# The fixed order of work on four engines, laid out anew, in an eight-core transformer kernel

## The edit

Only `TURNS` changes: the same beats, on the same engines, in another order. At the start VectorE does the first sum of squares (`a.red.0.0`) and the copy `b.hxb` ahead of `a.cos.0.0.0` and of `w.tab.1`; the warm products are spread differently, and TensorE gets `b.qk.0.0.1` and `a.v.0.0` ahead of `b.qk.0.0.0`. On VectorE two weight splits come ahead of `a.h2.0.0`, and the rest of them in another order. On GpSimd `w.bqs`, which waits for the load `small`, comes ahead of `w.band`, and the two loads `w.load_w2` move from the second half into the layers. The rest of the tables is reordered in the same way, to the last beat. The counters' values are worked out from the tables by `places`.

```diff
--- before.py
+++ after.py
@@ -51,67 +51,67 @@
     "PE": """
-        b.warm.0 b.warm.1 b.warm.2 b.warm.3 a.turn_x a.qk.0.0.0 a.qk.0.0.1 b.warm.4 b.warm.5 b.warm.6 b.turn_x a.qk.0.1.0 a.qk.0.1.1 b.qk.0.0.0 b.qk.0.0.1
-        a.v.0.0 b.warm.7 b.fw_q b.warm.8 a.turn_c.0.0.1 b.warm.9 a.v.0.1 b.warm.10 a.turn_c.0.0.0 a.turn_s.0.0.1 b.warm.11 a.turn_s.0.0.0 a.turn_c.0.1.1
-        a.turn_s.0.1.1 a.turn_c.0.1.0 b.warm.12 a.turn_s.0.1.0 a.sim.0.0 a.sim.0.1 b.qk.0.1.1 b.v.0.0 b.warm.13 b.qk.0.1.0 b.turn_c.0.0.1 b.turn_c.0.0.0
-        b.turn_s.0.0.1 b.turn_s.0.0.0 b.v.0.1 b.sim.0.0 a.turn_p.0.0.1 b.turn_c.0.1.0 b.turn_s.0.1.0 a.turn_p.0.0.0 a.turn_p.0.1.1 a.pv.0.0 a.turn_p.0.1.0
...
-        a.out.5 b.out.5 a.out.6 a.turn_w.1 b.up.6.0 a.up.7.1 a.up.7.0 b.up.7.0 a.attend b.turn_w.0 b.out.6 b.turn_w.1 b.up.7.1 b.attend a.attend_out a.out.7
-        b.attend_out b.out.7
+        b.warm.0 a.turn_x b.warm.1 b.warm.2 a.qk.0.0.1 a.qk.0.0.0 b.warm.3 a.qk.0.1.0 b.turn_x b.warm.4 b.warm.5 a.qk.0.1.1 b.warm.6 b.qk.0.0.1 b.warm.7
+        b.warm.8 a.v.0.0 b.warm.9 b.qk.0.0.0 b.warm.10 b.warm.11 b.fw_q a.turn_c.0.0.0 a.turn_s.0.0.0 a.v.0.1 b.warm.12 a.turn_c.0.0.1 b.warm.13
+        a.turn_c.0.1.1 a.turn_c.0.1.0 a.turn_s.0.1.1 a.turn_s.0.1.0 a.turn_s.0.0.1 b.qk.0.1.0 a.sim.0.0 a.sim.0.1 b.qk.0.1.1 b.v.0.0 b.turn_c.0.0.1
+        b.turn_s.0.0.1 b.turn_c.0.0.0 b.turn_s.0.0.0 b.v.0.1 b.sim.0.0 a.turn_p.0.0.0 a.turn_p.0.1.1 a.turn_p.0.0.1 b.turn_c.0.1.0 b.turn_s.0.1.0 a.pv.0.0
+        b.turn_c.0.1.1 b.turn_s.0.1.1 a.turn_p.0.1.0 b.sim.0.1 a.pv.0.1 a.fw_turn.0 a.wo.0.0 a.wo.0.1 b.turn_p.0.0.0 b.turn_p.0.0.1 a.ln.0.0 a.fw_up.0
...
+        b.out.3 b.up.5.0 b.up.5.1 b.out.4 a.turn_w.0 b.up.6.0 b.up.6.1 a.up.7.0 b.out.5 a.out.6 b.turn_w.0 a.turn_w.1 a.up.7.1 b.turn_w.1 b.up.7.1 b.up.7.0
+        b.attend a.attend b.out.6 a.attend_out a.out.7 b.attend_out b.out.7
     """,
     "DVE": """
-        a.momx a.xn a.hxb b.momx b.xn w.tab.0 w.tab.1 a.cos.0.0.0 a.red.0.0 b.hxb a.sin.0.0.0 a.unit.0.0 a.cos.0.1.0 a.red.0.1 a.cos.0.0.1 a.sin.0.1.0
-        a.unit.0.1 a.sin.0.0.1 a.sin.0.1.1 a.cos.0.1.1 b.fw_norm b.red.0.0 a.max.0.0.1 a.max.0.0.0 b.sin.0.0.0 b.cos.0.0.0 b.unit.0.0 a.max.0.1.1 b.sin.0.0.1
-        b.cos.0.0.1 b.red.0.1 b.cos.0.1.0 b.sin.0.1.0 a.scale.0.0.1 a.max.0.1.0 a.scale.0.0.0 b.unit.0.1 a.scale.0.1.1 b.max.0.0.1 a.scale.0.1.0 b.cos.0.1.1
-        b.sin.0.1.1 b.max.0.0.0 b.scale.0.0.1 b.fw_unit b.max.0.1.0 b.scale.0.0.0 a.h2.0.0 b.max.0.1.1 a.lnm.0.0 a.h2.0.1 b.scale.0.1.0 a.nrm.0.0 a.lnm.0.1
-        w.split_up.2 b.scale.0.1.1 b.h2.0.0 a.nrm.0.1 a.fw_act.0 a.product.0.0.2 w.split_up.6 a.res.0 w.split_up.5 b.lnm.0.0 w.split_up.0 b.fw_act.0
...
+        a.momx a.xn a.hxb b.momx b.xn w.tab.0 a.red.0.0 b.hxb a.cos.0.0.0 w.tab.1 a.sin.0.0.0 a.cos.0.1.0 a.red.0.1 a.unit.0.0 a.sin.0.1.0 a.unit.0.1
+        a.cos.0.0.1 a.cos.0.1.1 a.sin.0.1.1 a.sin.0.0.1 b.red.0.0 b.fw_norm a.max.0.0.0 b.cos.0.0.0 b.unit.0.0 b.sin.0.0.0 a.max.0.1.1 b.sin.0.0.1 b.cos.0.0.1
+        a.max.0.0.1 b.red.0.1 b.cos.0.1.0 b.sin.0.1.0 a.max.0.1.0 a.scale.0.0.1 a.scale.0.0.0 a.scale.0.1.1 b.unit.0.1 b.max.0.0.1 b.cos.0.1.1 a.scale.0.1.0
+        b.sin.0.1.1 b.max.0.0.0 w.split_up.7 b.fw_unit b.max.0.1.0 w.split_up.0 b.scale.0.0.0 b.scale.0.0.1 a.h2.0.0 b.max.0.1.1 a.lnm.0.0 a.h2.0.1
+        b.scale.0.1.0 a.lnm.0.1 a.nrm.0.0 b.scale.0.1.1 a.nrm.0.1 b.h2.0.0 w.split_up.3 a.fw_act.0 w.split_up.1 b.lnm.0.0 a.product.0.0.2 w.split_up.5 a.res.0
...
     """,
     "Activation": """
-        a.hx a.sq.0.0.0 a.xt a.sq.0.0.1 b.hx a.rs.0.0 a.sq.0.1.0 b.xt a.sq.0.1.1 a.rs.0.1 a.v.0.0 b.fw_sq a.v.0.1 b.sq.0.0.1 b.sq.0.0.0 a.tq.0.0.1 a.tq.0.0.0
-        a.tq.0.1.0 a.tq.0.1.1 b.fw_rs b.rs.0.0 a.exp.0.0.1 b.sq.0.1.1 a.exp.0.0.0 b.sq.0.1.0 b.v.0.0 a.exp.0.1.1 b.rs.0.1 b.tq.0.0.1 b.tq.0.0.0 b.v.0.1
-        a.exp.0.1.0 a.pc.0.0.1 b.tq.0.1.0 a.pc.0.0.0 a.pc.0.1.1 b.exp.0.0.1 a.pc.0.1.0 b.tq.0.1.1 a.oc.0.0 b.exp.0.0.0 a.oc.0.1 b.pc.0.0.1 a.fw_turn.0
...
+        a.hx a.sq.0.0.1 a.xt a.sq.0.0.0 b.hx b.xt a.sq.0.1.1 a.sq.0.1.0 a.rs.0.0 b.sq.0.0.1 a.v.0.0 a.rs.0.1 b.fw_sq a.tq.0.0.0 a.v.0.1 b.sq.0.0.0 a.tq.0.0.1
+        b.rs.0.0 b.sq.0.1.0 a.tq.0.1.0 a.tq.0.1.1 b.fw_rs a.exp.0.0.0 b.sq.0.1.1 a.exp.0.1.1 b.v.0.0 a.exp.0.0.1 b.rs.0.1 b.tq.0.0.1 b.tq.0.0.0 a.exp.0.1.0
+        b.v.0.1 a.pc.0.0.0 a.pc.0.1.1 a.pc.0.0.1 b.exp.0.0.1 b.tq.0.1.0 b.tq.0.1.1 a.pc.0.1.0 a.oc.0.0 b.exp.0.0.0 a.oc.0.1 a.fw_turn.0 b.exp.0.1.0 b.pc.0.0.0
...
     """,
     "Pool": """
-        a.rsx b.rsx w.band a.lnr.0.0 a.lnr.0.1 w.bqs b.lnr.0.0 b.lnr.0.1 a.lnr.1.0 a.lnr.1.1 b.lnr.1.0 b.lnr.1.1 a.rsy.0 a.rsy.1 w.load_w2.0 b.rsy.1 b.rsy.0
-        b.cm.1 a.cm.1 w.load_w2.1 b.cm.0 a.cm.0
+        a.rsx b.rsx w.bqs w.band a.lnr.0.0 a.lnr.0.1 b.lnr.0.0 w.load_w2.0 b.lnr.0.1 a.lnr.1.0 w.load_w2.1 a.lnr.1.1 b.lnr.1.0 b.lnr.1.1 a.rsy.0 a.rsy.1
+        b.rsy.0 b.rsy.1 b.cm.0 a.cm.0 a.cm.1 b.cm.1
     """,
```

More of the change, by code:

```diff
@@ L58 @@
[L58 to L69, removed]
@@ L70 @@
-        a.up.0.0 b.x1.0 a.turn_comb a.up.1.1 a.up.1.0 b.y.1 a.out.0 b.y.0 a.expert_bias a.up.2.1 a.up.2.0 b.project b.project_g a.out.1 b.scores.0 b.project_v
-        a.up.3.0 b.up.0.0 b.scores.1 b.turn_comb a.up.3.1 b.up.0.1 a.out.2 b.expert_bias a.up.4.1 b.up.1.1 b.up.1.0 a.up.4.0 b.out.0 b.up.2.1 b.up.2.0 b.out.1
-        a.up.5.1 b.up.3.1 a.out.3 b.out.2 b.up.3.0 a.up.5.0 b.up.4.1 b.up.4.0 b.out.3 b.up.5.1 a.out.4 b.up.6.1 a.up.6.0 a.up.6.1 b.out.4 b.up.5.0 a.turn_w.0
-        a.out.5 b.out.5 a.out.6 a.turn_w.1 b.up.6.0 a.up.7.1 a.up.7.0 b.up.7.0 a.attend b.turn_w.0 b.out.6 b.turn_w.1 b.up.7.1 b.attend a.attend_out a.out.7
@@ new lines @@
+        b.turn_c.0.1.1 b.turn_s.0.1.1 a.turn_p.0.1.0 b.sim.0.1 a.pv.0.1 a.fw_turn.0 a.wo.0.0 a.wo.0.1 b.turn_p.0.0.0 b.turn_p.0.0.1 a.ln.0.0 a.fw_up.0
+        b.pv.0.0 a.ln.0.1 b.fw_turn.0 b.turn_p.0.1.0 a.hn.0.0 b.wo.0.0 a.gate.0.0.2 b.turn_p.0.1.1 a.hn.0.1 b.ln.0.0 b.fw_up.0 a.gate.0.1.2 a.gate.0.1.0
+        a.fw_down.0 a.gate.0.1.1 b.pv.0.1 a.gate.0.0.0 a.gate.0.0.1 b.wo.0.1 b.hn.0.0 a.down.0.0.2 a.down.0.1.2 a.down.0.0.0 a.down.0.0.1 a.down.0.1.0
+        b.fw_down.0 b.ln.0.1 a.down.0.1.1 a.qk.1.0.0 a.qk.1.0.1 b.gate.0.0.0 b.gate.0.0.1 b.gate.0.0.2 a.qk.1.1.0 b.down.0.0.2 b.down.0.0.0 b.down.0.0.1
@@ new lines @@
+        a.qk.1.1.1 a.v.1.0 b.hn.0.1 b.qk.1.0.1 a.turn_c.1.0.0 a.turn_s.1.0.0 b.qk.1.0.0 b.gate.0.1.0 a.turn_c.1.0.1 b.gate.0.1.2 b.gate.0.1.1 a.turn_s.1.0.1
+        a.v.1.1 a.sim.1.0 a.turn_c.1.1.0 b.down.0.1.2 b.down.0.1.0 a.turn_s.1.1.0 b.down.0.1.1 a.turn_c.1.1.1 a.turn_s.1.1.1 b.qk.1.1.1 b.qk.1.1.0 a.sim.1.1
+        b.v.1.0 a.turn_p.1.0.0 b.turn_c.1.0.0 a.turn_p.1.0.1 b.turn_s.1.0.0 b.turn_c.1.0.1 b.turn_s.1.0.1 a.pv.1.0 b.sim.1.0 b.v.1.1 a.turn_p.1.1.1 a.wo.1.0
+        b.turn_c.1.1.0 b.turn_s.1.1.0 a.turn_p.1.1.0 b.turn_c.1.1.1 b.turn_s.1.1.1 a.fw_turn.1 a.ln.1.0 a.pv.1.1 b.sim.1.1 b.turn_p.1.0.1 a.hn.1.0
@@ new lines @@
+        b.turn_p.1.0.0 a.wo.1.1 b.pv.1.0 a.gate.1.0.0 a.ln.1.1 b.wo.1.0 a.gate.1.0.2 a.fw_up.1 a.hn.1.1 a.gate.1.0.1 b.turn_p.1.1.1 b.turn_p.1.1.0 b.ln.1.0
+        a.gate.1.1.2 b.fw_turn.1 a.fw_down.1 b.pv.1.1 a.gate.1.1.0 a.gate.1.1.1 a.down.1.0.2 b.wo.1.1 a.down.1.0.0 a.down.1.0.1 a.down.1.1.2 a.down.1.1.0
+        b.hn.1.0 a.down.1.1.1 b.ln.1.1 b.fw_up.1 a.x1.0 a.x1.1 b.gate.1.0.0 b.gate.1.0.1 b.hn.1.1 b.gate.1.0.2 b.fw_down.1 a.y.0 b.gate.1.1.2 a.y.1
+        b.gate.1.1.0 b.gate.1.1.1 b.down.1.0.2 a.project b.down.1.1.2 a.project_g b.down.1.0.0 a.project_v b.down.1.1.0 b.down.1.1.1 b.down.1.0.1 a.scores.0
@@ new lines @@
+        a.scores.1 b.x1.0 a.up.0.0 a.up.0.1 b.x1.1 a.turn_comb a.up.1.0 a.up.1.1 b.y.0 a.out.0 b.y.1 a.up.2.1 a.expert_bias a.up.2.0 b.project a.out.1
+        b.project_v a.up.3.0 b.project_g b.scores.1 b.scores.0 a.up.4.0 a.up.3.1 a.out.2 a.up.4.1 b.up.0.1 a.out.3 b.up.0.0 b.up.1.1 a.up.5.1 b.up.1.0
+        b.turn_comb b.out.0 a.up.6.1 b.expert_bias a.up.5.0 b.up.2.0 a.out.4 b.up.2.1 b.out.1 b.up.3.1 a.up.6.0 b.up.3.0 b.out.2 a.out.5 b.up.4.1 b.up.4.0
+        b.out.3 b.up.5.0 b.up.5.1 b.out.4 a.turn_w.0 b.up.6.0 b.up.6.1 a.up.7.0 b.out.5 a.out.6 b.turn_w.0 a.turn_w.1 a.up.7.1 b.turn_w.1 b.up.7.1 b.up.7.0
@@ L80 @@
-        b.sin.0.1.1 b.max.0.0.0 b.scale.0.0.1 b.fw_unit b.max.0.1.0 b.scale.0.0.0 a.h2.0.0 b.max.0.1.1 a.lnm.0.0 a.h2.0.1 b.scale.0.1.0 a.nrm.0.0 a.lnm.0.1
-        w.split_up.2 b.scale.0.1.1 b.h2.0.0 a.nrm.0.1 a.fw_act.0 a.product.0.0.2 w.split_up.6 a.res.0 w.split_up.5 b.lnm.0.0 w.split_up.0 b.fw_act.0
-        a.product.0.0.0 a.product.0.0.1 b.nrm.0.0 a.product.0.1.2 w.split_up.1 a.x2.0.0 b.res.0 a.product.0.1.0 b.h2.0.1 a.product.0.1.1 w.split_up.3
-        a.cos.1.0.0 b.product.0.0.2 a.x2.0.1 b.lnm.0.1 a.red.1.0 b.product.0.0.0 b.product.0.0.1 a.sin.1.0.0 b.nrm.0.1 b.x2.0.0 a.red.1.1 a.unit.1.0
@@ L84 @@
[L84 to L91, removed]
@@ L92 @@
-        a.cmax.1 b.top.0 a.cmax.0 b.expert_bias a.add.2 b.add.0 b.top.1 a.top.7 b.top.2 b.add.1 a.sparse.1 a.sparse.0 b.top.3 b.top.4 b.add.2 b.top.5 a.add.3
```

(43 more changed lines are left out.)

## What the kernel has to compute

```python
# x: (16, 256, 128); every sequence is independent
xn = layernorm(x)
x = x + fast_weights(xn) + local_transformer(xn)   # first half
xn = layernorm(x)
x = x + attention(xn) + experts(xn)                # second half

# local_transformer: two layers of
h = shift_token(x)                                 # half of the columns one token later
q, k, v = split(h @ wqkv)                          # 8 heads of 64
q, k = rotary_xpos(l2norm(q) * qs, l2norm(k) * ks)
x = x + local_attention(q, k, v) @ wo              # windows of 64 tokens and the one before
h = layernorm(shift_token(x)) * lg + lb
a, g = split(h @ w1 + b1)
x = x + (a * gelu(g)) @ w2 + b2
# fast_weights, for the first 256 tokens: q = l2norm(rms_norm(x @ Wq)); o = W1 (silu(W0 q) * (W2 q))
# attention: causal, compressed (means of 4 tokens) and top-64 softmax, summed, / 3, @ Wo
# experts: 8 experts, hidden 512, top 2 by a softmax gate
```

## The kernel as it stood

| | |
|---|---|
| time, median of 3 runs | 192.87 us (192.77 to 193.02) |
| the profiled execution's own time | 192.97 us |
| its span on the slowest core (core 5) | 191.1 us |
| spans of the eight cores | 189.1 to 191.1 us |
| TensorE busy | 178.1 us (93%) |
| VectorE busy | 159.5 us (83%) |
| ScalarE busy | 127.5 us (67%) |
| GpSimd busy | 18.0 us (9%) |
| TensorE busy from 15 to 20 us | 4.17 of 5 us |
| TensorE busy from 60 to 90 us | 28.95 of 30 us |

### Profiler output for the unedited kernel

One profiled execution on the slowest core, in us unless ns is written; L12 is line 12 of the kernel. 1 busy time (PEld: TensorE's weight loads), 2 busy tenths in 40 slices (PEclk: granted clock), 3 DMA queues, 4 the chain that ended last, 5 costly groups with the idle time before them and its releaser, 6 DMA issues.

```text
span 191.1 us, 4581 instructions; the slowest of 8 cores (189.1 to 191.1 us)
## 1 busy us (share of the span) xinstructions
PE 178.1 (93%) x1578; PEld 150.2 (79%) x1578; DVE 159.5 (83%) x515; ACT 127.5 (67%) x383; POOL 18.0 (9%) x45
## 2 busy tenths in 40 slices
PE   7876999699999999999998999899999999999993
PEld 7732784477889865856767998779989999999993
DVE  2379979999999999999998689789999998775822
ACT  2033678899985479989999953576527546866450
POOL 1240000000052010000001112403023000000000
PEclk9997899999999999999999999999999999999999
DMA  4899998210000001101010000140004200000001
...
DMA packets 5397, 12.84 MB, mean 67 GB/s; under 512 B 461, under 2 KB 3327, under 8 KB 4863
## 3 DMA queue, kind: packets, MB, share of 16 engines
...
HBM read 11.24 MB, written 0.26 MB: 60 GB/s over the span
## 4 chain that ended last, share of the span: by engine, by line
PE 57%; DVE 29%; issue 8%; ACT 3%; POOL 2%; DVEq 0%; ACTq 0%
PE ps L916 51%; DVE ssq L744 4%; PE ps L919 4%; DVE qk_sum L713 3%; DVE bufA L619 3%; PE ps L923 2%; DVE bufB L619 2%; DVE bufC L619 2%; DVE ge L772 2%; POOL rstd L406 1%; DVE xn L653 1%; DVE xT L782 1%; DVE stats L645 1%; DVE hT L782 1%; ACT bufB L524 1%
## 5 line engine op out<-in xcount | busy, mean ns | idle before, releaser
L578 ACT ACTIVATE qkT<-ps,small 128x256 f32<-128x256 f32 x64 | 25.1, 481 | 13.4 <-PE ps L916 13.4
L916 PE MATMUL ps<-m_w,qkT 128*128 128x128 f32 x256 | 30.8, 275 | 0.0
L916 PE MATMUL ps<-wqkv,hT 128*128 128x512 f32 x48 | 25.8, 646 | 4.2 <-DVE hT L670 3.2
L916 PEld LDWEIGHTS ps<-m_w,qkT 128*128 128x128 f32 x256 | 29.6, 192 | 0.0
L524 ACT ACTIVATE bufB<-ps,ssq 128x128 f32<-128x128 f32 x64 | 28.6, 471 | 0.5 <-DVE ssq L745 0.5
L916 PE MATMUL ps<-x_hi,m_w_hi 128*128 128x256 f32 x64 | 19.1, 298 | 0.0
L916 PE MATMUL ps<-x_lo,m_w_hi 128*128 128x256 f32 x64 | 17.9, 279 | 0.0
L916 PE MATMUL ps<-x_hi,m_w_lo 128*128 128x256 f32 x64 | 17.8, 279 | 0.0
L916 PEld LDWEIGHTS ps<-wqkv,hT 128*128 128x128 f32 x48 | 8.1, 196 | 11.2 <-issue 7.9
L405 POOL TENSOR_SCALAR rstd<-meanvar 128x1 f32<-128x1 f32 (+1 forms) x14 | 3.9, 276 | 110.8 <-DVE meanvar L624 110.8
L524 ACT ACTIVATION_READ_ACCUMULATOR bufB<-ps,ssq 128x1 f32 x64 | 13.8, 216 | 0.0
...
## 6 DMA issues: line engine op xcount, KB each, us to landing
...
```

The lines of the kernel that those rows point to most:

```text
L578: last = nc.scalar.activation(hbuf[:, s, a % 2, 2 * t + i, :], bank[:, 1 - t, S * i:S * (i + 1)], ACT.Relu, bias=m_b1[:, a, 2 * t + i:2 * ...
L916: return nc.tensor.matmul(out, a, b, start=start, stop=stop, skip_group_check=shared)
```

## Measured

Faster: a run takes 0.8% less time than it did.

| | before | after |
|---|---|---|
| time, median | 192.94 us | 191.49 us (191.14 to 191.57, 4 runs) |
| ratio to before | | 0.992, 95% interval 0.9902 to 0.9938 |
| spans of the eight cores in the profiled execution | 189.1 to 191.1 us | 188.6 to 189.7 us |
| TensorE busy / VectorE busy on the slowest core | 178.1 / 159.5 us | 177.4 / 159.8 us |

The account below looks back on a forecast made before the run. Busy time was taken as unchanged, so only idle time or the clock could gain, bounded by the 2.0 us between cores 5 and 1; 192.9 - 1.3 - 0.4 + 0.4 = 191.6 us, range 189.7 to 193.6.

Parts of the forecast that it names:

- The first step: At 13 to 20 us, TensorE waits 2.56 us for VectorE's late copy; an earlier copy closes most of this, clock stays up.
- The size of that step: Start of the kernel, gap and clock: minus 1.3 us, out of the 2.0 us between cores 5 and 1.
- A further 0.4 us for the earlier first score product: Start of the kernel: the first score product comes earlier, worth minus 0.4 us.
- Plus 0.4 us for two weight splits ahead of the first residual sum: VectorE, first sequence: two splits of 0.68 us add 1.4 us to that branch, about two thirds hidden: plus 0.4 us.
- Later orders zero: From 54 us on TensorE is almost always busy, so reordering there counts zero, give or take 1 us.
- the 2 MB load harmless: The load behind the band's cast starts some 3 us later, which the splits at 42 us should not feel.
- The bad case: TensorE short of work at 45 to 60 us and in layer two, 1.4 us unhidden, clock dips: 194.2 us; slower 0.26.

## Looking back

### Why the time was right and three terms of the sum were not

**What the change is worth, and where.** The main cause of the 1.45 us is the start. The kernel before in which only the start was put into the new order, up to layer 0's score products, took 191.36 us, as little as the kernel with everything reordered (191.49 us). Inside the start, about 0.85 us are a dip of TensorE's clock that no longer comes. This was shown in two ways, each with one edit to the kernel before: eight more products without a reader, put into the gap on TensorE, gave 192.21 us, and the second sequence's shifted copy (VectorE's `b.hxb`) with the sum of squares before it, moved ahead of the cosine product and the second table step, gave 192.14 us, both against 193.0 us.

**The first step: the late copy leaves TensorE idle, and the clock falls behind the gap.** Right. Before, on the slowest core, TensorE stood for 2.56 us until the copy came, and the products behind it soon ran at half speed:

```profile
16.00:18.00 2.00, 2.00 (x4) 0.85 (x4) 1.90 (x6) 1.06 (x3) 0.00 (x0) 0.72 0.99 286
18.00:20.00 2.00, 2.00 (x3) 0.67 (x2) 1.97 (x4) 0.36 (x2) 0.00 (x0) 0.50 0.92 258
```

The granted clock (third number from the end) was 0.72 and then 0.50, the level of 1.2 GHz; after, it is 1.00 in the stretch. With the copy put back behind the cosine product and the second table step in the kernel after, the time rose to 192.67 us. The Trainium skill, "TensorE: Matmul & The Clock Gate", section "What's actually happening", has only a half and a full rate for this clock. The trace agrees: in half-microsecond slices it reads 1.00 up to 16.5 us, 0.87 in the next one and 0.50 from 17 to 18 us, so the 0.72 is an average.

**The size of that step: 1.3 of the 2.0 us by which one core without a dip was shorter.** Mis-sized: it measured 0.85 us. The 2.0 us compared two cores that differed in more than the clock behind the gap. The shorter one had also begun its first table step (VectorE's `w.tab.0`) at 9.84 us instead of 11.05 us. Span less the start of that step is 179.26 us for it and 180.05 us for the slow one, so the dip was worth 0.8 us, and that could have been read before the change.

**A further 0.4 us for the earlier first score product.** Wrong: it was the same gain counted twice. From the first table step to VectorE's first score maximum, which waits for that product, the slow cores took 17.4 us before, the core without a dip 16.6 us, the kernel with only the gap filled 16.5 us and the kernel after 16.4 us. The time was lost to products at half clock and came back with the clock; moving the copy alone gave 192.14 us, no more than filling the gap (192.21 us).

**Plus 0.4 us for two weight splits ahead of the first residual sum.** Wrong: they cost nothing. With the splits moved back behind the other sequence's first residual sum, the first residual sum came 1.2 us earlier, but the time was 191.38 us against 191.49 us. VectorE owes the splits in any order: counted from the first table step, the second sequence's last residual sum of layer 0 came 0.3 us later with the splits moved back, and the whole span was 0.3 us longer (179.2 against 178.88 us).

**Later orders zero, the 2 MB load harmless.** Right as far as the time shows. The load was issued at 14.69 us instead of 11.45 us and landed in 18.0 us; the first split ran at 43.9 us without waiting. The later orders, the splits among them, take 0.25 us off the span counted from the first table step (178.88 against 179.13 us), and the two times, 191.49 and 191.36 us, don't show it. The bad case, TensorE short of work from 45 to 60 us (put at 194.2 us, though 192.9 + 1.4 is 194.3), did not come: TensorE was busy there for 14.33 of 15 us before and 14.41 us after.

**What the sum left out.** The latest core starts its first table step earlier: at 10.78 us after, and at 10.41 us with only the start new, against 11.05 us before. VectorE works through its sequence in order, and the second sequence's statistics, which stand ahead of that step, come behind the first sequence's copy. That copy waits for a transpose that TensorE began at 7.59 us on the slowest core before, behind four warm products (products of constants whose result nobody reads), and at 6.82 us after, behind one. The input was ready before: the first transpose started 1.1 us behind the end of the normalisation on the slowest core before and 0.7 us behind it after. With the gap filled or the copy moved alone the latest first table step stayed late (11.16 and 11.24 us), and these kernels stop at 192.2 us; the whole new start reaches 191.4 us. That these 0.8 us are the earlier step fits the profiled executions: from the first table step on, the kernel with only the copy moved and the one with the new start take the same time (179.10 and 179.13 us). It is not proved: with the three warm products put back in the kernel after, the step was late again (11.18 us), but the rest of the span shrank by 0.2 us and the time was only 0.15 us higher, within its uncertainty.

So the time came out by luck (191.6 us forecast, 191.49 us measured): 0.85 us for the dip and some 0.6 us that the sum did not have happened to come near 1.3 + 0.4 - 0.4 us. How the 0.6 us divide is open. The profiled executions of the kernels before and after put 0.3 us on an earlier first step and 0.3 us on the shorter span behind it; the kernel with only the new start reached the same time with 0.6 us of an earlier first step.
